# A four-layer selective-scan network: x projections move into the convolution's stage, and the output stage is streamed in another order

### What is the reference?

```python
v = group_norm(x)                                # 32 groups
xi, z = split(v @ in_proj_w.T)                   # 384 and 384 channels
xi = silu(depthwise_conv3x3(xi) + conv_b)        # layers 1, 2, 3; layer 0 has none
xs = [rows(xi), columns(xi), flipped rows(xi), flipped columns(xi)]    # 4 directions k
dts, B, C = split(x_proj_w[k] @ xs[k])           # 12 (layer 2: 96), 16 and 16 rows
dt = softplus(dt_w[k] @ dts + dt_bias[k])
h = exp(dt * A) * h + dt * xs[k] * B             # scan over 4096 positions, 16 states
y = sum over k of (C . h + D * xs[k])            # turned back to row order
y = layer_norm(y over 384 channels) * ln_w + ln_b
x = x + (y * silu(z)) @ out_proj_w.T
```

### What was edited?

The x projections of all four directions are made in `norm_conv`, chunk by chunk, as soon as u of the chunk is there: in layers 0 and 1 two directions share one pass (88 rows of output), in layer 2 each has its own pass of 128 rows. Rows of directions 1 and 3 are written columnwise into SBUF and stored to memory once, behind the last chunk. The convolution streams with the input projection instead of following it; VectorE now has 7, 8 and 6 of the 9 taps in layers 1, 2 and 3, and ScalarE fills the padded image. The first chunk's loads for the scan are issued in `norm_conv`. `scan` has no projection of x. `out_gated` replaces `out_proj` in layers 0 to 2: it does the layer norm statistics of all chunks first, and then z, gate and output projection chunk by chunk. The diff, cut to its core (blank lines dropped):

```diff
-PE_LAG, PE_Z, PE_SKIP, PE_Y, PE_XD, PE_TR = 3, 1, 4, 5, 5, 6
-ACT_B, ACT_XD, ACT_IN, ACT_LOG, ACT_YT, ACT_Y, ACT_TR = 4, 0, 2, 3, 3, 6, 7
+PE_LAG, PE_Z, PE_SKIP, PE_Y, PE_TR = 3, 1, 4, 5, 6
+ACT_B, ACT_IN, ACT_LOG, ACT_YT, ACT_Y, ACT_TR = 4, 2, 3, 3, 6, 7
...
-PE_TAPS = 4
+PE_TAPS = (0, 2, 1, 3)
...
+PASSES = (((0, 2), (1, 3)), ((0, 2), (1, 3)), ((0,), (2,), (1,), (3,)))
...
+                    def store_even(c):
+                        sp.wait_ge(xd_copied, c * COPIES + NP // 2)
+                        at = slice(c * T, (c + 1) * T)
+                        for i, ks in enumerate(passes[:NP // 2]):
+                            for j, k in enumerate(ks):
...
+                    def store_odd():
+                        sp.wait_ge(xd_copied, COPIES * NCH)
+                        for i, ks in enumerate(passes[NP // 2:]):
+                            for j, k in enumerate(ks):
+                                b_at, c_at = RANK[l], RANK[l] + NS
+                                for half, tile in enumerate(odd_tiles(l, i)):
+                                    rows, n = tile[j * M:(j + 1) * M], NCH // len(odd_tiles(l, i))
...
+                    for c in range(2, NCH):
+                        store_even(c)
+                        if c == NCH - 2:
+                            sp.wait_ge(xn_made, NCH * NCB)
+                            if l in (1, 2):
+                                sp.wait_ge(x_saved, 16)
+                            sp.wait_ge(spread_b, ROWS * 16)
+                            sp.dma_start(diag[:, 0].rearrange("p q g t -> p (q g t)"),
+                                         eye_dram[0, 0:P * EYE].rearrange("(p x) -> p x", p=P)).then_inc(diag_loaded, 16)
+                            sp.wait_ge(in_mm, NCH)
+                            sp.dma_start(c_all[:, 0:2], c_rows(l, 0, 0, 0).partition_broadcast(P)).then_inc(c_loaded, 16)
...
+                    def keep_x(c):
+                        for i, ks in enumerate(passes):
+                            n, rows = c * NP + i, len(ks) * M
+                            act.wait_ge(xd_mm, n + 1)
+                            src = ps[0:rows, 6 + n % 2, :]
+                            if i < NP // 2:
+                                wait(act, even_stored[c % 2], c // 2 * EVEN)
+                                nc.scalar.activation(staged(i, c)[0:rows], src, ACT.Copy).then_inc(xd_copied, 1)
+                                continue
+                            tiles = odd_tiles(l, i - NP // 2)
+                            src = src.rearrange("p (h w) -> p h w", w=W)
+                            n = W // len(tiles)
+                            for half, tile in enumerate(tiles):
+                                dst = tile[0:rows].rearrange("p (w h) -> p h w", h=H)[:, c * RW:(c + 1) * RW]
+                                nc.scalar.activation(dst, src[:, :, half * n:(half + 1) * n],
+                                                     ACT.Copy).then_inc(xd_copied, 1)
                     nc.scalar.preload_act_table_set("natural_log_exp_and_others")
...
+                    for c in range(NCH + 1):
+                        if c:
+                            silu(c - 1)
+                        if c + 4 < NCH:
+                            normalise(c + 4)
+                        if c + 3 < NCH:
+                            fill_pad(c + 3)
+                        if c:
+                            keep_x(c - 1)
...
+                    def taps(c):
+                        pe.wait_ge(pad_made, min(c + 2, NCH))
+                        for d in range(NDB):
+                            if c:
+                                pe.wait_ge(cv_step, step_of(c - 1, 0, d))
+                            for tap in range(PT):
+                                mm = nc.tensor.matmul(
+                                    ps[:, d, :].rearrange("p (r w) -> p r w", w=W), tap_w[:, tap, d, :],
+                                    v[:, d, c * RW + tap // 3:c * RW + tap // 3 + RW, tap % 3:tap % 3 + W],
+                                    start=tap == 0, stop=tap == PT - 1)
+                            mm.then_inc(cv_mm, 1)
...
+                    def project_x(c):
+                        if last:
+                            return
+                        ready_u(pe, c)
+                        for i, ks in enumerate(passes):
+                            n, rows = c * NP + i, len(ks) * M
+                            wait(pe, xd_copied, copies_of(n - 2))
+                            for d in range(NDB):
+                                w = (i * NDB + d) * rows
+                                mm = nc.tensor.matmul(ps[0:rows, 6 + n % 2, :], xp_w[:, w:w + rows],
+                                                      u[:, d, c * T:(c + 1) * T], start=d == 0, stop=d == NDB - 1)
+                            mm.then_inc(xd_mm, 1)
...
+                    for c in range(NCH + 1):
+                        if c + 1 < NCH:
+                            taps(c + 1)
+                        if c + 3 < NCH:
+                            project_in(c + 3)
+                        if c:
+                            project_x(c - 1)
             nc.all_engine_barrier(sems_to_clear=all_sems)
...
-                    def project_x(k, n, bank, d):
-                        if k > 1 and d == 0:
-                            pe.wait_ge(xw_loaded, (k - 1) * 16)
-                        mm = nc.tensor.matmul(as_chunk(ps[0:M, bank, :], k),
-                                              xp_w[:, k % 2, d, 0:M], in_order(u, k, d, n),
-                                              start=d == 0, stop=d == NDB - 1)
-                        if d == NDB - 1:
-                            mm.then_inc(xd_mm, 1)
...
-                                if d == 1 and g >= PE_XD and k + 1 < K:
-                                    if g == PE_XD:
-                                        pe.wait_ge(dt_made, unit(this, NDB - 1) + 1)
-                                    project_x(k + 1, n, Z_BANK, g - PE_XD)
                                 if nxt and g == PE_TR:
...
-                                if d == 2 and k + 1 < K and g == ACT_XD:
-                                    act.wait_ge(xd_mm, S + NCH + 1)
-                                    wait(act, xd_stored, S * 32)
-                                    nc.scalar.activation(xd_out[0:M], ps[0:M, Z_BANK, :],
-                                                         ACT.Copy).then_inc(xd_copied, 1)
...
+        def out_gated(l, b):
...
+                            pe.wait_ge(yc_made, NCH)
+                        pe.wait_ge(gate_made, (c + 1) * NDB)
+                        wait(pe, res_made, c)
+                        for cb in range(NCB):
+                            for d in range(NDB):
+                                mm = nc.tensor.matmul(
+                                    ps[0:CB, OUT + cb, :], out_w[:, d, cb * CB:(cb + 1) * CB],
+                                    y_of(c, d), start=d == 0, stop=d == NDB - 1)
+                        mm.then_inc(out_mm, 1)
...
+                    for c in range(NCH + 2):
+                        if c < NCH:
+                            mean(c)
+                        if c >= 2:
+                            variance(c - 2)
+                        if c in (5, 7):
+                            project_z((c - 5) // 2)
+                    for c in range(NCH):
+                        if c + 2 < NCH:
+                            project_z(c + 2)
+                        project_out(c)
...
+                def _(act):
+                    def squares(c):
+                        act.wait_ge(yc_made, c + 1)
+                        wait(act, ss_made, c - 1)
+                        nc.scalar.activation(sq[:, c % 2], y_of(c), ACT.Square).then_inc(sq_made, 1)
...
+                    for c in range(NCH):
+                        silu(c)
+                        if c + 2 < NCH:
+                            normalise(c + 2)
...
+                    def scale(c):
+                        dve.wait_ge(rs_made, c + 1)
+                        dve.wait_ge(sq_made, c + 1)
+                        dve.wait_ge(yc_made, c + 1)
+                        for d in range(NDB):
...
+                    def add_x(c):
+                        dve.wait_ge(out_mm, c + 1)
...
+                        nc.vector.tensor_tensor(xc, xc, ps[0:CB, OUT:OUT + NCB, :], ALU.add).then_inc(res_made, 1)
+                        dve.wait_ge(res_made, c + 1)
+                        chunk_stats(c, stats_made)
...
+                    for c in range(NCH):
+                        if c + 2 < NCH:
+                            scale(c + 2)
+                        if c + 1 < NCH:
+                            gate(c + 1)
+                        add_x(c)
...
-                out_proj(l, b)
+                if l < 3:
+                    out_gated(l, b)
+                else:
+                    out_proj(l, b)
```

(140 more changed lines are left out.)

315 lines of the change are left out of this document (203 added, 112 removed).

### Where does the old version spend its time?

One profiled execution on the slowest core, in us unless ns is written; L12 is line 12 of the kernel. 1 busy time (PEld: TensorE's weight loads), 2 busy tenths in 40 slices (PEclk: granted clock), 3 DMA queues, 4 the chain that ended last, 5 costly groups with the idle time before them and its releaser, 6 DMA issues. The chain is left out here.

```text
span 30207.7 us, 612992 instructions
## 1 busy us (share of the span) xinstructions
PE 28498.1 (94%) x244800; PEld 20286.3 (67%) x244800; DVE 25621.6 (85%) x23482; ACT 19104.5 (63%) x38088; POOL 23845.1 (79%) x10772
## 2 busy tenths in 40 slices
PE   9998998998999899899899989989989998998998
PEld 6775775774677577577467757757746775775774
DVE  7987996996798799699679879969968987996996
ACT  5665774774566577477466657747746665774774
POOL 7986995994798699599479869959947986995994
PEclk9999999999999999999999999999999999999999
DMA  3332332331333233233133323323313332332331
GB/s 100 100 95 71 102 103 67 106 108 43 97 101 94 71 102 102 69 105 109 42 97 100 94 71 102 103 69 105 109 43 97 102 91 74 102 101 69 106 107 43
DMA packets 3579914, 2695.33 MB, mean 89 GB/s; under 512 B 3269236, under 2 KB 3273548, under 8 KB 3323832
## 3 DMA queue, kind: packets, MB, share of 16 engines
q1 hardware_dynamic: 353272, 2592.36, 23.8%
q10 hardware_dynamic: 3223872, 64.57, 6.5%
HBM read 2545.53 MB, written 123.73 MB: 88 GB/s over the span
## 5 line engine op out<-in xcount | busy, mean ns | idle before, releaser
L868 POOL TENSOR_TENSOR regB<-regB,regA 128x1024 f32<-128x1024 f32 x9216 | 21558.4, 2369 | 1760.6 <-ACT carry L714 1743.2
L828 DVE TENSOR_TENSOR_SCAN regB<-regB,carry,ps 128x512 f32<-128x512 f32 x16128 | 19217.5, 1259 | 1197.4 <-PE ps L583 1177.4
L725 ACT ACTIVATE regB<-regB,a_neg 128x512 f32<-128x512 f32 x18432 | 12225.6, 712 | 0.6
L583 PEld LDWEIGHTS ps<-regA,regB 64*128 64x128 f32 x147456 | 8992.5, 188 | 4164.4 <-issue 3185.4
L583 PE MATMUL ps<-regA,regB 64*128 64x128 f32 x147456 | 10739.4, 285 | 77.5 <-DVE regB L828 59.0
L597 PE MATMUL ps<-ident,regB 128*128 128x128 f32 x73728 | 10083.6, 280 | 184.3 <-POOL regB L868 125.2
L597 PEld LDWEIGHTS ps<-ident,regB 128*128 128x128 f32 x73728 | 7906.5, 141 | 1349.6 <-POOL regB L868 317.6
L714 ACT ACTIVATE carry<-regB 128x2 f32<-128x2 f32 x9216 | 1900.2, 206 | 5949.7 <-DVE regB L828 5358.8
L858 POOL TENSOR_TENSOR regB<-regB,u 128x512 f32<-128x512 f32 x1152 | 1630.5, 1415 | 2142.0 <-DVE regB L811 2142.0
L828 DVE TENSOR_TENSOR_SCAN regB<-regB,ps 128x512 f32<-128x512 f32 x2304 | 2624.5, 1201 | 375.1 <-PE ps L583 341.4
L544 PE MATMUL ps<-u,xp_w 128*44 128x512 f32 (+3 forms) x2304 | 1678.7, 834 | 158.4 <-ACT L744 114.0
(11 more groups left out here) (81 smaller groups left out, 14465.4 us busy)
## 6 DMA issues: line engine op xcount, KB each, us to landing
regA<-xd SPq DMA_DIRECT2D x1536, 1024.0 KB, 4.7
regA<-eye SPq DMA_DIRECT2D x384, 2048.0 KB, 7.7
regA<-x_in SPq DMA_DIRECT2D x16, 1536.0 KB, 14.4
x_keep<-regA SPq DMA_DIRECT2D x8, 3072.0 KB, 18.8
regA<-x_keep SPq DMA_DIRECT2D x16, 1536.0 KB, 15.9
regB<-xd SPq DMA_DIRECT2D x128, 192.0 KB
xd<-regB ACTq DMA_DIRECT2D x96, 256.0 KB
xd<-regB ACTq DMA_DIRECT2D x192, 88.0 KB
```

The lines of the kernel that those rows point to most:

```text
L583: mm = nc.tensor.matmul(b.rearrange("p (t s) -> p s t", s=2), dtuT[at, up, q, :], diag[at, cp, q, g], start=True, stop=True)
L725: nc.scalar.activation(decays[:, g % 2, s], dt[:, up, :], ACT.Exp, scale=a_neg[:, c[0], d, 2 * g + s:2 * g + s + 1]).then_inc(a_made, 1)
L828: nc.vector.tensor_tensor_scan(ring[:, g % RING, s, way], decays[:, g % 2, s, way], b[:, s, way], 0.0 if begun else carry[:, d, at:at + 1] ...
L868: nc.gpsimd.tensor_tensor(ring[:, g % RING], ring[:, g % RING], c_all[:, g], ALU.mult).then_inc(g_made, 1)
```

### How fast was the old version?

| what (first image, profiled execution) | us |
|---|---|
| profiled execution's own time, and its span | 30209.58, 30207.7 |
| layer 1: norm_conv | 2382.8 to 2530.0 |
| layer 1: scan, up to its first VectorE scan instruction | 2530.0 to 2577.3 |
| layer 1: rest of the scan | 2577.3 to 4651.9 |
| layer 1: out_proj | 4651.9 to 4820.4 |
| layer 2: norm_conv | 4820.4 to 4972.6 |
| layer 3: norm_conv, out_proj | 7247.1 to 7394.5, to 7563.6 |
| one VectorE tap step of one channel block (L333) | 0.747 |
| busy share of the span: PE, DVE, POOL, ACT | 94%, 85%, 79%, 63% |

### What was expected?

The prediction took the scan to bound the kernel, PE setting its pace where it also projects x. 30255 - 980 (scan) - 90 (norm_conv and scan start) - 480 (output stage) = about 28700 us, between 28350 and 29150.

### Did it help?

Faster: a run takes 5.5% less time than it did.

The kernel after takes 28594.77 us (median of 4 runs, 28578.37 to 28609.39); the kernel before, run beside it, 30261.14 us. The ratio is 0.9449, 95% interval 0.9433 to 0.9466: 1666 us less. The forecast was 28700 us, between 28350 and 29150.

The account below looks back on a forecast made before the run.

Parts of the forecast that it names:

- TensorE sets the scan's pace where it also projects x: Scan: PE and POOL both nearly full, PE setting the pace in three directions: 21.8, 21.3 us a unit against 20.5 without projection.
- The scan: Three directions lose the projection: 24 units each save 1.3, 0.8 and 1.3 us, about 82 us a scan, some 980 over 12.
- the pace after the change: Scan: units of the first three directions fall to the 20.5 us of the last direction, which has no projection.
- the pace before: Second layer's scan: 147 or 150 scan instructions in 200 us with a projection, 21.8 or 21.3 us a unit at 16 each.
- the forecast 81.6: One scan's gain: 24 x 1.3, 24 x 0.8 and 24 x 1.3 us over three directions, about 82 us.
- POOL cannot go below 20.4 us: Scan: floor of a unit on POOL, 8 x 2.369 + 1.415 = 20.4 us.
- norm_conv and the start of the scan: Ahead of the first scan instruction: layer 1 saves 16 us, layer 3 12, layer 2 even, layer 0 even or 5 worse; about 90 over four images.
- What remained ahead of the first scan instruction: Start of each scan: the 47 us ahead of its first scan instruction shrink to about 13.
- The output stage: out_proj's stage of 169 us becomes 128 us: 40 us saved, 12 times, 480 us.
- The stream of 8 chunks at 10.3 us: New output stage: behind the statistics, a PE-bound stream of about 10.3 us a chunk.
- the statistics ahead of it: New output stage: layer norm statistics come first and take about 40 us.
- the 128 it used: New output stage: total of 128 us for statistics (about 40 us) and a stream of about 10.3 us a chunk.

### Why was the prediction right, and where its terms were off?

**The main cause is shown.** The forecast had said that TensorE sets the scan's pace where it also projects x, and that the scan gives most of the gain; that step holds. The kernel before made the x projections of three directions inside the scan, three matmuls in the middle one of the three channel blocks of each chunk. With these matmuls cut to one of 64 columns, and the waits, the copy and the stores kept, the kernel before took 28968.8 us instead of 30191.6 (1223 us less). With matmuls of the same size and reads put back into the kernel after, it took 29744.0 us instead of 28529.2 (1215 us more). With the copy, the stores and their waits left out and the matmuls kept, nothing was gained (30274.4 us instead of 30191.6). So the time that TensorE spent in those matmuls, and not what hung on their result, is the main part of the 1666 us.

**How they cost so much in a scan that POOL and VectorE nearly fill as well.** The timeline of the kernel before shows one chunk's three projections (columns: start us, duration us, engine, line):

```profile
2808.85 1.89 PE L544 MATMUL ps<-u,xp_w 128*44 128x512 f32 x2
...
2812.78 1.89 PE L544 MATMUL ps<-u,xp_w 128*44 128x512 f32 x2
...
2816.06 2.37 POOL L868 TENSOR_TENSOR regB<-regB,regA 128x1024 f32<-128x1024 f32 x1 [1.63 <-ACT carry L714]
...
2816.40 2.45 DVE L828 TENSOR_TENSOR_SCAN regB<-regB,carry,ps 128x512 f32<-128x512 f32 x2 [2.07 <-PE ps L583]
...
2817.30 1.89 PE L544 MATMUL ps<-u,xp_w 128*44 128x512 f32 x2
...
2819.99 2.36 POOL L868 TENSOR_TENSOR regB<-regB,regA 128x1024 f32<-128x1024 f32 x1 [1.56 <-ACT carry L714]
...
2820.33 4.79 DVE L828 TENSOR_TENSOR_SCAN regB<-regB,carry,ps 128x512 f32<-128x512 f32 x4 [1.48 <-PE ps L583]
```

TensorE works in order, and each projection delays the B of the next pair by 1.89 us. VectorE runs dry (waits of 2.07 and 1.48 us), then GpSimd behind it (1.63 and 1.56 us). Most of the loss is not made up in the rest of the chunk, where TensorE, VectorE and GpSimd are each near full. The block with the projections takes 25.1 us where they read columnwise and 23.3 us where they read row by row, the same block of the last direction, without them, 20.6 us. 1223 us over 288 chunks are 4.2 us a chunk, and the projections themselves take 5.67 us (columnwise) or 3.17 us (rowwise), 4.8 us on average.

**The scan was forecast at 980 us and gave 1177.** The direction and place were right, and so was the pace after the change: units of the first three directions were to fall to the last direction's 20.5 us, and in the second layer they average 20.4. The mis-sized term is the pace before. It was read from windows of 200 us as 147 and 150 scan instructions, so 21.8, 21.3 and 21.8 us a unit; whole directions of that scan give 21.97, 21.58 and 21.97 us. The second direction's window of 150 has only 148 instructions that begin in it. Over 72 units of that scan the pace before makes 15 of the 19 us by which its gain of 100.5 us exceeds the forecast 81.6.

The reason given for the floor, "POOL cannot go below 20.4 us", was wrong although the pace came out near it. It was worked out from the mean length of one GpSimd instruction, 2.369 us, but consecutive ones overlap in the records: busy time over count is 21558.4/9216 = 2.34 us before and 2.335 after, and with 1.42 us for the product with u a unit needs 20.1 us. Single units of 20.1 us stand in both kernels. What holds the average at 20.4 to 20.6 us was not tested by a run.

**norm_conv and the start of the scan were forecast to gain 90 us and gave 38.** Layer 1 gained more than forecast (24.8 us against 16). Layer 3 gave 6.4 (12 were forecast), layer 2 lost 6.1 (forecast: even), and layer 0 lost 15.5 (forecast: even or 5 worse). One term is missing from the forecast, the end of the stage in layers 0 to 2: the stores of the columnwise rows are issued behind the last chunk, and the barrier waits for SyncE to get through them. This is read from the trace; no run tested it. Layer 2, kernel after, timeline:

```profile
4715.63 0.62 ACT L484 ACTIVATE xd_odd<-ps 128x256 f32<-128x256 f32 x1
4716.28 0.30 SPq L332 DMA_DIRECT2D xd<-regA  x1
...
4717.10 2.63 SPq L337 DMA_DIRECT2D c<-regA  x1
4719.77 2.22 SPq L332 DMA_DIRECT2D xd<-regA  x1
4722.03 4.35 SPq L334 DMA_DIRECT2D b<-regA  x1
4726.43 3.12 SPq L337 DMA_DIRECT2D c<-regA  x1
4729.59 2.39 SPq L332 DMA_DIRECT2D xd<-xd_odd  x1
...
4735.44 1.28 ACT L868 ACT_TABLE_LOAD   x1 [19.19 <-PEq L602]
```

The last result is copied at 4716.3 us and the scan starts at 4735.4: 19.2 us in which no compute engine works. In layers 0 and 1 ScalarE's idle time there is 11.0 and 9.5 us. These ends make 39.7 us an image, more than the 13 us that are missing (22.5 forecast, 9.6 measured), so in layers 1 and 2 the chunks ahead of the end took less time than forecast. Layer 3 has no such stores, and why it gained 6.4 us and not the forecast 12 stays open. What remained ahead of the first scan instruction was as forecast (about 13 us; 11.3 in all three layers).

**The output stage was forecast to gain 480 us and gave 404 by the stage table, 371 by putting the old stage back.** The stream of 8 chunks at 10.3 us was sized well: it takes the 80 us from 4457 to 4537 us of layer 1, of which TensorE is busy for 76.2. The mis-sized term is the statistics ahead of it, put at about 40 us: they took 50 us. The forecast's own sum was loose, too: 40 and 8 x 10.3 make 122 us, not the 128 it used; the stage took 133.5 to 135.2. Windows of the two parts in the kernel after (columns: length, then busy and count of PE, weight loads, DVE, ACT, POOL, then clock, DMA share, GB/s):

```profile
4407.00:4457.00 50.00, 31.88 (x56) 10.72 (x56) 35.25 (x32) 29.86 (x33) 21.02 (x16) 0.81 0.35 81
4457.00:4537.00 80.00, 76.24 (x168) 30.30 (x168) 44.85 (x63) 17.18 (x18) 0.00 (x0) 0.96 0.00 0
```

In the first part no engine is near full. It is a chain from the mean's matmul to the centring on VectorE to the square on ScalarE to the sum on GpSimd to the variance's matmul, and the stream waits for its end. The granted clock is 0.50 for its first 15 us, where a mean's matmul takes 2.05 us against 1.10 us later.

**The sum came as close as it did partly by luck, because the errors had opposite signs:** 197 us more in the scan, 52 less in norm_conv and 76 less in the output stage, by the first image's stages times four.

### What carries over to other kernels?

Where several engines near full hand work round in small pieces, one engine's extra work that comes in a lump can cost nearly its whole length (here 4.2 of 4.8 us), even if the average over the stage looks as if it could be hidden; look at the waits right behind the lump, and move it to a stage where an engine has room. Read a pace from whole loops, not from a few windows cut at round times, whose counts take in the instructions cut by their edges. Work out an engine's floor from busy time over count, not from the mean length of one instruction, since neighbours overlap in the records. When results are gathered to be stored once, add the time to issue those stores at the end: here the barrier behind them waited for SyncE for 9.5 to 19.2 us.

### What did the runs show of the hardware?

- A float32 matmul record of 512 columns took 0.945 us reading u with a step of 64 elements (256 bytes) and 0.528 us reading it in a row, with weights and output of the same size. The Trainium skill's page "SBUF — State Buffer", section "Door 1: The DMA port swizzle (why `[64,N]` ≈ `[32,N]`)", says that SBUF is read in lines of 16 bytes and each step to a new line pays a penalty; the trace agrees, since every element here lies in another line and the record took 1.8 times as long. The kernel after reads rowwise and lets ScalarE write the result columnwise, which took about 1.05 us for a copy (L484) against 0.59 us for a rowwise one (L477), on an engine with time to spare.
- SyncE needed 0.3 to 0.45 us to issue each store of one chunk's rows (24 to 192 KB), also where six followed one another directly. Of the nine stores of gathered rows (128 KB to 1.5 MB) at the end of layer 2's norm_conv the first two and the eighth took 0.3 to 0.43 us and the six others 1.71 to 4.35 us each.
- In the statistics part of the new output stage the granted clock was 0.81, where TensorE was busy for 31.9 of 50 us; in the stream behind it, 0.96. Within that part it was 0.50, the lower of the two levels (1.2 and 2.4 GHz), up to 4422 us of the trace. It had fallen to 0.50 at about 4400 us, in the tail of the scan, after waits of 1.2 us for GpSimd between short groups of matmuls, and TensorE then stood idle for 3.81 us ahead of the first mean. The two records of a mean's matmul took 2.04 to 2.07 us at that level, and 1.10 us from 4424 us on.
- Without the copy, the stores and their waits in the scan, the kernel before was 83 us slower (ratio 1.0026, 1.0014 to 1.0037). In the traces the longer time lies in the scans, 5.4 us in each on average, of which 3.2 us in the last direction, which has no projection. Why is open; no run was made on it.
